# Neighbour selection of a cross-attention and graph kernel: three distance blocks in one run, square sums from PSUM, marks on ScalarE, the next x turned among the strips

**Profiler page.** The page is one execution under the profiler, slowest core; times in us unless marked ns, Lnnn a source line. Parts: engine busy times, 40 slices in busy tenths (PEclk is TensorE's granted clock), DMA queues, the critical chain, the costliest instruction groups (busy, mean ns, idle before and its releaser), DMA issues.

```text
span 587.6 us, 14890 instructions
## 1 busy us (share of the span) xinstructions
PE 532.2 (91%) x5480; PEld 393.4 (67%) x5481; DVE 412.1 (70%) x841; ACT 244.8 (42%) x452; POOL 186.0 (32%) x154
## 2 busy tenths in 40 slices
PE   2997699999799999999979997999799979999876
PEld 1676577667587677766757675767675767767655
DVE  3558786967877654686788668876877598855644
ACT  5164467314554227741454235422562156423521
POOL 9300232906070023190607151624254243401000
PEclk9998989999999999999989998999899999999969
DMA  8920003302112000321211213020303030000000
GB/s 287 331 86 2 0 2 109 104 31 71 51 53 82 0 14 0 104 81 54 62 56 39 96 17 102 28 107 14 104 28 107 0 118 16 0 1 15 1 0 16
DMA packets 18660, 35.10 MB, mean 60 GB/s; under 512 B 1660, under 2 KB 1760, under 8 KB 18636
## 3 DMA queue, kind: packets, MB, share of 16 engines
q1 hardware_dynamic: 18444, 34.73, 18.2%
q10 hardware_dynamic: 192, 0.05, 0.0%
HBM read 33.14 MB, written 1.64 MB: 59 GB/s over the span
## 4 chain that ended last, share of the span: by engine, by line
PE 67%; DVE 16%; issue 12%; ACT 3%; DVEq 1%; ACTq 1%; POOLq 0%; POOL 0%
PE psK L1073 9%; PE psS L1073 9%; PE psB L1054 8%; PE psK L1186 6%; PE psA L1042 4%; PE psK L1195 4%; PE psS L1327 4%; DVE tile_max L844 3%; DVE near L922 3%; PE psS L1281 2%; DVE marked L928 2%; PE psS L1216 2%; PE psK L1293 2%; DVE lre L775 1%; PE psA L1247 1%
## 5 line engine op out<-in xcount | busy, mean ns | idle before, releaser
L420 POOL TENSOR_TENSOR ctx_lo<-ctx,ctx_hi 128x1536 f16<-128x1536 f32 (+2 forms) x35 | 90.0, 2597 | 0.0
L478 POOL TENSOR_TENSOR diag<-strip,ident_half 128x128 f32<-128x128 f32 x32 | 17.7, 558 | 150.8 <-ACT strip L537 150.8
L545 ACT ACTIVATE u_hi<-psA 128x400 f16<-128x400 f32 x28 | 14.1, 504 | 97.2 <-PE psA L1042 97.2
L1073 PE MATMUL psK<-ctx_hi 128*128 128x512 f16 (+1 forms) x154 | 50.2, 326 | 0.2
L1073 PE MATMUL psK<-ctx_hi,ctx_lo 128*128 128x512 f16 (+1 forms) x154 | 50.2, 326 | 0.0
L1073 PE MATMUL psK<-ctx_lo,ctx_hi 128*128 128x512 f16 (+1 forms) x154 | 50.2, 326 | 0.0
L782 DVE TENSOR_TENSOR u_lo<-psA,u_hi 128x400 f16<-128x400 f32 x28 | 16.1, 575 | 47.2 <-ACT u_hi L545 47.2
L654 ACT ACTIVATE probs<-psS,mask_cur 128x400 f32<-128x400 f32 x72 | 39.9, 595 | 11.9 <-PE psS L1285 11.9
L488 POOL TENSOR_TENSOR rstd<-moments,power 100x1 f32<-100x1 f32 x8 | 4.4, 555 | 127.6 <-DVE moments L950 127.6
L844 DVE TENSOR_REDUCE tile_max<-psS 100x4 f32<-100x512 f32 x48 | 30.9, 686 | 16.1 <-PE psS L1216 15.5
L1073 PE MATMUL psS<-ctx_hi 128*128 128x384 f16 (+1 forms) x154 | 38.4, 272 | 0.0
(11 more groups left out here) (310 smaller groups left out, 1441.2 us busy)
## 6 DMA issues: line engine op xcount, KB each, us to landing
ctx<-in_ctx SPq DMA_DIRECT2D x23, 768.0 KB, 4.7
ctx<-in_ctx SPq DMA_DIRECT2D x7, 512.0 KB
xq<-in_x SPq DMA_DIRECT2D x8, 200.0 KB
xr<-in_x SPq DMA_DIRECT2D x8, 200.0 KB
out<-pts SPq DMA_DIRECT2D x8, 200.0 KB
ctx<-in_ctx SPq DMA_DIRECT2D x21, 72.0 KB
k_stash<-in_L_xattn_Wq SPq DMA_DIRECT2D x1, 1024.0 KB, 11.3
k_stash<-in_L_xattn_Wk SPq DMA_DIRECT2D x1, 1024.0 KB, 13.5
```

The costliest lines, as they stand in the source:

```text
L420: pool.tensor_tensor(ctx_lo[0:rows, i + t0:i + t1, :], landing(c, o)[0:rows, t0:t1, :], ctx_hi[0:rows, i + t0:i + t1, :], ALU.subtract).th ...
L1073: last = nc.tensor.matmul(strip_banks[k % 2][:, 0:D - k * P], left[:, c, k * P:k * P + P], right[:, c, k * P:D], start=i + j == 0, stop=False)
```

**Timings so far.**

| what | us |
|---|---|
| median of three runs (lowest, highest) | 590.49 (588.59, 595.17) |
| profiled execution: time, span | 589.37, 587.6 |
| busy PE / DVE / ACT / POOL | 532.2 / 412.1 / 244.8 / 186.0 |
| chain that ended last | PE 67%, DVE 16%, issue 12%, ACT 3% |
| in a batch with one tile: last sums on TensorE end | 296.10 |
| same batch: two chunks of queries on TensorE | 297.69 to 299.03 |
| same batch: spread of the reciprocals on TensorE begins | 301.39 |
| granted clock of TensorE, 287 to 300, 300 to 308, 308 to 322 | 1.00, 0.79, 1.00 |

**Reference program.**

```python
# x (8,100,512), ctx (8,1444,512), mask (8,1444)
Q, K, V = x @ Wq.T + bq, ctx @ Wk.T + bk, ctx @ Wv.T + bv      # by head
attn = softmax(where(mask, Q K^T / sqrt(16), -inf))
x1 = layernorm(x + (attn V) @ Wo.T + bo) * ln_g + ln_b
# graph, on xyz = ctx, points = x1, w_center = w_neighbor = fside
d2  = sq[:, :, None] + sq[:, None, :] - 2 * einsum('bdn,bdm->bnm', xyz, xyz)
idx = top_k(-d2, 8)
for i in range(4):
    p = leaky_relu(points, 0.01)
    g = take_along_axis(p, idx)                                # 8 neighbours
    c = einsum('oi,bin->bon', w_center[i], p)
    gn = einsum('oi,bikn->bokn', w_neighbor[i], g)
    points = (c + gn.sum(axis=2)) / 9 + points
```

**Patch.**

- Each of the four distance blocks has its own place in `near`, the strip lies in it, and the subtraction is in place. VectorE forms block one and selects from it, then forms blocks two to four in one run, then selects from two and three, does the reciprocals and the division, and selects from four. The part right of the diagonal reads the square sums from PSUM (`psA`), the mirrored part reads ScalarE's copy.
- ScalarE makes the marks (`near / TAKEN`, in f16) that VectorE made. The ones of the diagonal come from a matmul of two identities into the bank of the turned adjacency, which is f32 now.
- The next x is turned on TensorE within the strips (ahead of the fourth part's graph step) instead of after the mirrors; the mirrors stand ahead of the square sums; all four chunks of the next queries stand ahead of the spread.
- The third bank of scores is `psB` instead of `psA`.

```diff
-TAKEN = -3e38
+TAKEN = -2.0 ** 120
...
-        strips = [sb(f"strip{i}", [P, D - i * P]) for i in range(KC)]
+        near = sb("near", [P, KC, D])
+        strips = [near[:, i, i * P:D] for i in range(KC)]
         diag = sb("diag", [P, D])
         sq_half = sb("sq_half", [P, D])
-        near = sb("near", [P, D])
-        near8 = sb("near8", [P, NBR])
-        marked = sb("marked", [P, D])
+        near8 = sb("near8", [P, KC, NBR])
-        marked = sb("marked", [P, D])
...
-        s_banks = [*psS, psA]
+        s_banks = [*psS, psB]
+        x_bank = psG[1]
...
+        X_PART = 4
...
+                if first:
+                    x_turned(1)
+                else:
+
+                    sc.wait_ge(marked_ready, b * KC)
                     sc.wait_ge(mirror_done, b * 2)
                     sc.wait_ge(diag_ready, b * KC)
                     for j, part in enumerate(strip_parts):
                         for k, i0, i1 in part:
                             if i1 == TILES:
                                 strip_out(b, k)
+                        if j == X_PART and not last:
+                            x_turned(b + 1)
                         if j == 1:
                             adjacency(b - 1, 0)
                         if j % 2 == 1:
@@ -643,6 +649,7 @@
                         if j == 1:
                             adjacency(b - 1, 1)
                 sc.wait_ge(sq_done, b + 1)
+                sc.wait_ge(near_ready, b * KC + 1)
                 sc.activation(sq_half[:], psA[:], ACT.Copy).then_inc(sq_ready, 1)
                 with sc.Fori(0, n) as s:
...
-                if not last:
-                    x_turned(b + 1)
+
+                def marks(i):
+                    sc.wait_ge(marked_ready, b * KC + i + 1)
+                    sc.activation(adj[:, i, :], near[:, i, :], ACT.Copy, scale=1.0 / TAKEN).then_inc(adj_ready, 1)
+
+                if not first:
+                    sc.wait_ge(adjT_done, b * KC)
+                for i in range(KC - 1):
+                    marks(i)
                 sc.wait_ge(comp_done, b + 1)
                 if not first:
                     sc.wait_ge(ctxn32_ready, b)
@@ -672,6 +686,7 @@
                 if not first:
                     sc.wait_ge(o_done, b)
                 sc.activation(ctxn[0][:].rearrange("p t l -> p (t l)"), ctxn32, ACT.Copy).then_inc(ctxn_hi_ready, 1)
+                marks(KC - 1)
                 if not last:
                     queries(b + 1)
                     convert(b + 1, range(LOADS - 1, LOADS))
...
-                if not first:
-                    v.wait_ge(adjT_done, b * KC)
-                v.wait_ge(sq_ready, b + 1)
-                for i in range(KC):
+                def distances(i):
+
                     lower = i * P
-                    if i == KC - 1 and not last:
-
-                        tiles = result()
                     if i:
-                        v.wait_ge(mirror_done, b * 2 + (1 if i < KC - 1 else 2))
                         o = (0, 0, P, 0)[i]
-                        v.tensor_tensor(near[:, 0:lower], psG[i // (KC - 1)][:, o:o + lower], sq_half[:, 0:lower], ALU.subtract)
-                    v.wait_ge(strip_ready, b * KC + i + 1)
-                    v.tensor_tensor(near[:, lower:D], strips[i][:], sq_half[:, lower:D], ALU.subtract).then_inc(near_ready, 1)
+                        v.wait_ge(sq_ready, b + 1)
+                        v.tensor_tensor(near[:, i, 0:lower], psG[i // (KC - 1)][:, o:o + lower], sq_half[:, 0:lower], ALU.subtract)
+                    v.tensor_tensor(near[:, i, lower:D], strips[i], psA[:, lower:D], ALU.subtract).then_inc(near_ready, 1)
+
+                def select(i):
+
                     v.wait_ge(near_ready, b * KC + i + 1)
-                    carried(v)
-                    v.max(near8[:], near[:]).then_inc(near8_ready, 1)
+                    carried(v, 2 * i)
+                    v.max(near8[:, i, :], near[:, i, :]).then_inc(near8_ready, 1)
                     v.wait_ge(near8_ready, b * KC + i + 1)
-                    carried(v)
-                    v.match_replace(marked[:], near8[:], near[:], TAKEN).then_inc(marked_ready, 1)
-                    v.wait_ge(marked_ready, b * KC + i + 1)
-
-                    v.scalar_tensor_tensor(adj[:, i, :], marked[:], TAKEN, ident_wide[:, D - P - i * P:2 * D - P - i * P],
-                                           ALU.is_equal, ALU.add).then_inc(adj_ready, 1)
-                if last:
+                    carried(v, 2 * i + 1)
+                    v.match_replace(near[:, i, :], near8[:, i, :], near[:, i, :], TAKEN).then_inc(marked_ready, 1)
+
+
+                v.wait_ge(mirror_done, b * 2 + 2)
+                v.wait_ge(strip_ready, b * KC + KC)
+                v.wait_ge(sq_done, b + 1)
+                distances(0)
+                select(0)
+                for i in range(1, KC):
+                    distances(i)
+                select(1)
+                select(2)
+                if not last:
+                    tiles = result()
+                    select(3)
+                else:
+                    select(3)
                     result()
                 if not last:
...
-                    dst = adj_banks[t % 2][:, 0:D // 2].bitcast(F16)
+                    dst = adj_banks[t % 2]
+                    nc.tensor.matmul(dst[:, t * P:t * P + P], ident_16[:], ident_16[:], start=True, stop=False, skip_group_check=True)
                     for i in range(KC):
-                        last = nc.tensor.transpose(dst[:, i * P:i * P + P], adj[:, i, t * P:t * P + P], ident_16[:])
+                        last = nc.tensor.matmul(dst[:, i * P:i * P + P], adj[:, i, t * P:t * P + P], ident_16[:],
+                                                start=False, stop=i == KC - 1, skip_group_check=True)
                     last.then_inc(adjT_done, 1)
...
+                        if j == X_PART and not last_batch:
+                            x_turned(b + 1)
...
+                if first:
+                    pe.wait_ge(max_done, (before + n) * NG)
+                    x_turned(1)
+
                 pe.wait_ge(row_max_ready, before + n)
 
                 pe.wait_ge(k_ready, (before + n) * 2)
                 nc.tensor.transpose(psK[1][0:NH, 0:L], row_max[:], ident[0:L, 0:L]).then_inc(maxT_done, 1)
 
-                pe.wait_ge(max_done, (before + n) * NG)
-                pe.wait_ge(diag_ready, b * KC + KC)
-                if not first:
-                    pe.wait_ge(u_lo_ready, b * BLOCKS)
-                nc.tensor.matmul(psA[:], ones[:], diag[:], start=True, stop=True).then_inc(sq_done, 1)
-
                 pe.wait_ge(q_lo_ready, (b + 1) * KC)
                 pe.wait_ge(strip_ready, b * KC + KC)
+                if not last_batch:
+                    pe.wait_ge(xT_ready, b + 2)
                 for i in range(1, KC):
                     o = (0, 0, P, 0)[i]
                     for r in range(i):
                         last = nc.tensor.transpose(psG[i // (KC - 1)][:, o + r * P:o + r * P + P], strips[r][:, (i - r) * P:(i - r) * P + P], ident[:])
                     if i >= KC - 2:
                         last.then_inc(mirror_done, 1)
-                if not last_batch:
-                    if not first:
-                        pe.wait_ge(pts_ready, b * BLOCKS)
-                    x_turned(b + 1)
+
+                pe.wait_ge(diag_ready, b * KC + KC)
+                if not first:
+                    pe.wait_ge(u_lo_ready, b * BLOCKS)
+                nc.tensor.matmul(psA[:], ones[:], diag[:], start=True, stop=True).then_inc(sq_done, 1)
 
                 pe.wait_ge(v_ready, before + n)
                 pe.wait_ge(neg_max_ready, b + 1)
...
-                        if scores is psA:
-                            pe.wait_ge(sq_ready, b + 1)
+                        if scores is psB and not first:
+                            pe.wait_ge(pts_ready, b * BLOCKS)
...
+                    if e == 0:
+                        pe.wait_ge(near_ready, b * KC + KC)
                     last = nc.tensor.matmul(psA[:, 0:KC * L], compact[:, e, :], pv[:, e, :], start=e == 0, stop=e == 1)
                 last.then_inc(comp_done, 1)
                 if not last_batch:
 
-                    pe.wait_ge(near_ready, b * KC + KC - 1)
-                    queries(b + 1, range(0, KC // 2))
+                    queries(b + 1, range(KC))
 
                 pe.wait_ge(rec_wide_ready, b * 2 + 2)
                 for t in range(KC):
                     for e in range(2):
                         last = nc.tensor.matmul(psS[0][:, t * L:t * L + L], rec_wide[:, e, t * P:t * P + P], ident_16[0:L, 0:L], start=e == 0, stop=e == 1)
                 last.then_inc(spread_done, 1)
-                if not last_batch:
-                    queries(b + 1, range(KC // 2, KC))
 
```

More of the change, by code:

```diff
@@ L60, in xattn_graph_kernel @@
         bias_parts = sb("bias_parts", [P, P], F16)
-        ident_wide = sb("ident_wide", [P, 2 * D - P], F16)
         ones = sb("ones", [P, P])
```

(28 more changed lines are left out.)

**Outcome.** New time over old: 1.0325, so slower.

The changed kernel took 611.02 us (608.62 to 611.12), the kernel before 590.64 us beside it: a ratio of 1.0325, 95% interval 1.026 to 1.0389. It is 20 us slower, and 1 us above the range that was given.

What follows compares the result with a forecast made beforehand. TensorE carries most of the chain, but from square sums to attention output it hangs on VectorE or ScalarE. Terms 5 x 0.4 + 2 x 4.4 + 1 us sum to 12 us slower; predicted 601 us, range 587 to 610.

Steps and rivals of the forecast that it cites:

- VectorE relieved: One-tile batches, VectorE ahead of the reciprocals: some 5 us out; reciprocals near 296.8 instead of 299.80, ctxn_hi 301.1 instead of 302.82.
- ScalarE gives it back: ScalarE behind ctxn_hi, one-tile batches: last marks ahead of queries wait for the fourth selection; actT after 6.9 us, not 4.75.
- Batches with more tiles: Two such batches before the last: no gain from VectorE; 1.3 us lost by queries, 2.5 by marks, 0.65 by later start.
- The clock: TensorE ahead of the key products: idling some 3 us may cost clock too, a few tenths each.
- The strips and the net of the small terms: Later start costs 0.65 us in multi-tile batches; one-tile batches lose 0.4 us net each; last batch and tail 1 us.
- The other side: Shorter wait ahead of spread keeps TensorE's clock, fourth selection hides: one-tile batches keep 2 us, 582 us; over 1% faster 0.19.

Runs made afterwards that it cites:

- both orders mended: Changed kernel with the fourth marks behind the copy of the queries and two of four query chunks behind the spread again: 576.53 us, ratio 0.9771 to the kernel before.

**Why the prediction had the direction and the place right and the size short.**

The prediction was 601 us, range 587 to 610, slower by over 1% with a chance of 0.60. Measured were 611.02 us against 590.64. Its sum of 12 us on the 590.49 us of the kernel before gives 602.5 us, 1.5 more than the 601 it named.

**Main cause.** The change moved the fourth marks to ScalarE and put them ahead of the copy of the next batch's queries. ScalarE runs its program in order, so queries, context conversion and the first copy of the next turned tile (actT) all wait for VectorE's fourth selection. TensorE needs actT for the key products, waits 2.15 us for it, and then runs most of those products at 1.2 GHz. With the marks and the queries in the other order, and nothing else changed, the kernel took 584.84 us: 26.2 us less, more than the whole loss. A wait of ScalarE for VectorE's fourth marks, put alone at the same place of the kernel before, took that from 590.35 to 619.17 us; ScalarE idled 3.56 us there, against 2.05 us in the changed kernel.

**VectorE relieved: right.** The prediction took some 5 us out of VectorE's run ahead of the reciprocals in a batch with one tile, and then let TensorE's sums bind, with the start of ctxn_hi 1.7 us earlier. Counted from the square sums, which themselves start 0.5 to 1.1 us later behind the score maxima, the reciprocals came at 10.0 us instead of 13.9 and ctxn_hi at 14.0 us instead of 17.0. The first subtraction, 2.77 us before with both operands in SBUF while GpSimd was converting context, took 0.69 us with one operand in PSUM. In the kernel before it took 2.67 to 2.88 us in the five batches where it ran beside GpSimd's conversion and 0.69 us in the other three; in the changed kernel it ran beside the conversion in five batches too and took 0.69 us in all eight. The Trainium skill, GPSIMD Engine Reference, Specifications, says that GpSimd's SBUF interfaces are shared with VectorE and contended by VectorE instructions "in a 2-port perf mode or with two SBUF inputs"; the trace agrees with that for the two-input kind.

**ScalarE gives it back: right, in place and size.** Predicted were 6.9 us from ctxn_hi to actT instead of 4.75; measured, 6.80. Batches with more tiles, whose reciprocals had always waited for the sums, gained nothing from VectorE and paid 3.7 and 3.4 us for marks and query chunks up to actT, and 0.5 us each in the strips: 4.2 and 3.9 us, where the prediction had 4.4 us each. All four query chunks ahead of the spread cost 1.0 to 1.2 us in each batch with one tile: with two of them moved back alone the kernel took 603.31 us.

**The clock: the mis-sized term.** The prediction expected TensorE to idle some 3 us ahead of the key products, put the clock that this costs down as "a few tenths each" and left it out of the sum. The idling measured 2.1 to 2.7 us, and the lower clock behind it cost 1.5 to 2.5 us in each of seven batches, 12.7 us together, the largest term of all. The rows were there: in the trace of the kernel before, in a stretch with a granted clock of 0.75 behind a wait of 2.36 us, the output projection's first four matmuls of 512 columns took 1.91 us, against 1.03 us for four of the same size soon after. In the changed kernel the key products ran at 0.62, sixteen matmuls in 1.8 to 1.9 us instead of 1.06. That this is idle time and nothing about the products was shown by filling it: with eight useless matmuls behind each output projection actT came no earlier, the key products ran at full speed, and the kernel took 601.09 us. With this term the sum of 12 us becomes 24.7, some 4 us above the 20.4 measured, mainly because the other terms were put a little too high: without the clock the stages lost 8.9 us. The Trainium skill, TensorE: Matmul & The Clock Gate, section "What's actually happening", has the array half-rate after idleness and lets activity release it. The traces agree, with a stretch at 0.62 behind idle time and 1.00 where the useless matmuls ran. How often a wait is followed by the lower clock is not settled by its length alone: 2.36 us in the kernel before were followed by it in three of five batches, 2.1 to 2.7 us in the changed kernel in seven of seven.

**The strips and the net of the small terms: right to within 2 us.** Turning x within the strips, the diagonal's matmuls and the Exp run behind the first subtraction were given 0.65 us a batch and the tail 1 us; the stage from the score maxima to the next Exp took 4.9 us more over seven batches, 0.7 us each, and the end 1.2 us more. For the five batches with one tile the prediction left 0.4 us each, 2 us in all; from the first Exp to actT they gained 3.3 us together and in the strips they paid 3.9 us, so 0.6 us was left.

**The other side: real, but not in this kernel.** The strongest way to a faster kernel was given as 582 us, if the fourth selection hid behind other work and the shorter wait ahead of the spread kept the clock up. The selection does not hide where the marks stand; with the marks behind the queries it does (584.84 us), and with two query chunks behind the spread as well the kernel took 576.53 us, ratio 0.977 (0.9737 to 0.9805). So the change is worth some 2%, part of it by the clock (0.988 granted in the mean, 0.974 in the kernel before), and two places in two programs turned it into a loss of 3%.

**What to carry to other kernels.**

When work moves to an engine with slack, look at what stands behind it in that engine's order, and not at its busy share: ScalarE was busy 43% of the time, and 0.6 us of marks in the wrong place cost 26 us, because they wait for the last selection while the next batch waits for them. Put such work behind everything that another engine needs next. Price a new wait of TensorE at its length plus the slow products behind it, taken from a place in the same trace where it has just idled about as long; that gives a size, and not a certainty, as such a wait does not always bring the lower clock.

**What the hardware showed beyond that.**

- The price of the clock can exceed the wait. In the batch shown TensorE waited 2.15 us, and the key stage grew by 1.5 us; in others the stage grew by up to 2.5 us after the same wait. It varies from batch to batch: with two query chunks moved back, and waits of 2.1 to 2.6 us, two of seven batches kept the 5.34 us of a stage at full speed, the others took 6.85 to 7.95.
- A shorter wait need not cost anything: the 1.23 us ahead of the output projection, in the changed kernel as in the one with the marks moved, was followed by matmuls at full speed in the first seven batches, and so was the 1.60 us behind the useless matmuls. In the last batch of both kernels, where no queries are computed ahead of it and another wait of 0.87 us comes just before, the same 1.23 us was followed by four matmuls in 1.95 us instead of 1.07; with both orders mended the same place ran at full speed again, so the length of the waits does not settle it.
- A subtraction of 128x512 f32 reads PSUM as fast as SBUF (0.69 us for both when nothing else runs), and only the form with two SBUF operands was drawn out beside GpSimd's conversion, up to 2.88 us.
